# Four output buffers in place of two in the last pass of a vision-tower layer kernel

**Trace summary.** How to read it: one execution, slowest core, us unless ns; L and a number is a source line. 1 busy time by engine, 2 the same in 40 slices (tenths; PEclk the granted TensorE clock), 3 DMA queues, 4 the chain that set the end, 5 groups by cost and what they waited for, 6 DMA issues and landing times. The chain is left out here.

```text
span 2436.6 us, 54739 instructions
## 1 busy us (share of the span) xinstructions
PE 2119.7 (87%) x20464; PEld 1449.9 (60%) x20464; DVE 1750.1 (72%) x3873; ACT 1377.1 (57%) x2556; POOL 973.0 (40%) x937
## 2 busy tenths in 40 slices
PE   2989899898998989989898998989986688999982
PEld 1656566565665656656565565665653466777761
DVE  3667858778587785867958679586785657666871
ACT  2556655566555665656656565555654555665650
POOL 4133342534425344253442534425332346434663
PEclk9999999999999999999999999999997799999995
DMA  4000100101001010010100101001002223336869
GB/s 144 21 21 27 35 33 15 47 27 45 29 15 47 27 43 32 15 46 27 47 27 21 40 27 47 27 21 40 8 28 78 90 86 115 115 108 176 261 207 237
DMA packets 77189, 152.42 MB, mean 63 GB/s; under 512 B 9420, under 2 KB 52728, under 8 KB 73480
## 3 DMA queue, kind: packets, MB, share of 16 engines
q1 hardware_dynamic: 61896, 107.83, 14.6%
q0 software_dynamic: 15040, 41.11, 4.7%
HBM read 88.39 MB, written 60.51 MB: 61 GB/s over the span
## 5 line engine op out<-in xcount | busy, mean ns | idle before, releaser
L395 PE MATMUL bank<-x_h,wah 128*128 128x384 f16 x1056 | 352.8, 334 | 10.9 <-DVE x_l L1016 8.5
L396 PE MATMUL bank<-x_l,wah 128*128 128x384 f16 x1056 | 351.6, 333 | 0.0
L397 PE MATMUL bank<-x_h,wal 128*128 128x384 f16 x1056 | 350.4, 332 | 0.0
L910 ACT ACTIVATE full<-bank,col 128x384 f32<-128x384 f32 x384 | 218.7, 583 | 122.8 <-PE bank L397 120.1
L669 POOL TENSOR_TENSOR hid_l<-full,hid_h 128x384 f16<-128x384 f32 x192 | 187.4, 983 | 205.3 <-ACT hid_h L912 205.1
L395 PE MATMUL bank<-hid_h,wah 128*128 128x384 f16 x768 | 251.7, 328 | 17.8 <-issue 11.9
L397 PE MATMUL bank<-hid_h,wal 128*128 128x384 f16 x768 | 251.8, 328 | 0.0
L396 PE MATMUL bank<-hid_l,wah 128*128 128x384 f16 x768 | 251.8, 328 | 0.0
L1449 POOL DMA_INDIRECT chosen_rows<-ey,goes_to x156 | 155.3, 996 | 213.7 <-ACT ey L1560 181.6
L660 POOL TENSOR_TENSOR pat_l<-raw,pat_h 128x2304 f16<-128x2304 f32 x24 | 110.1, 4586 | 269.3 <-ACT pat_h L905 269.1
L1684 DVE TENSOR_SCALAR clipped<-bank,job_b 128x256 f32<-128x256 f32 x312 | 136.3, 478 | 105.8 <-ACT eh_h L1551 105.0
(11 more groups left out here) (304 smaller groups left out, 6387.7 us busy)
## 6 DMA issues: line engine op xcount, KB each, us to landing
raw<-patches SPq DMA_DIRECT2D x24, 1152.0 KB, 5.1
xs<-sorted_rows SPq DMA_DIRECT2D x78, 258.0 KB, 2.9
yt<-chosen_rows SPq DMA_DIRECT2D x32, 576.0 KB, 5.4
residual_dram<-hin SPq DMA_DIRECT2D x24, 384.0 KB, 2.7
staged<-residual_dram SPq DMA_DIRECT2D x32, 288.0 KB, 5.8
out<-ob SPq DMA_DIRECT2D x16, 289.0 KB
staged<-layer_weights SPq DMA_DIRECT2D x6, 768.0 KB, 4.4
out<-ob SPq DMA_DIRECT2D x16, 288.0 KB
```

Of the source, the lines that this page charges most:

```text
L395: pe.matmul(o, wh, xh, start=(k == 0), stop=False)
L396: pe.matmul(o, wh, xl, start=False, stop=False)
L397: mm = pe.matmul(o, wl, xh, start=False, stop=(k == len(terms) - 1))
L910: a = act.activation(f, o[:, 0:N], ACT.Gelu_apprx_tanh, bias=bias(col, "ff1", m), scale=INV)
```

**Starting point.**

| | us |
|---|---|
| median of 3 runs | 2436.01 |
| lowest, highest | 2433.05, 2441.89 |
| the profiled execution's own time | 2438.83 |
| its span in the profile | 2436.6 |
| PE busy | 2119.7 (87% of the span) |
| DVE busy | 1750.1 (72%) |
| ACT busy | 1377.1 (57%) |
| POOL busy | 973.0 (40%) |
| DMA, mean over the span | 63 GB/s |

**Computes.**

```python
h = tokenizer(x)                                  # 16 images, 576 patches, width 256
h = concatenate([cls_tok, h], axis=1)             # 577 tokens an image
h = h + mingru2(layernorm(h))                     # two recurrent layers: gate, candidate
n = layernorm(h)
top_w, top_i = top_k(softmax(relu(n @ r1 + b1) @ r2 + b2), 2)   # 6 experts, 2 chosen
w = softmax(top_w)
out = h + sum(w[k] * expert[top_i[k]](n) for k in (0, 1))       # expert: three products
```

**Change tried.** The two output buffers `ob` of the last pass, which had memory of their own, are replaced by four. They lie in `gate`, `forget`, `soft` and `cand`, the recurrence's buffers of 128 x 2 x 384 floats each, of which the first 289 columns of each half are used. Fold h writes and stores buffer h % 4, each buffer has its own semaphore, and DVE waits for the store of fold h - 4 where it waited for that of fold h - 2.

```diff
-ob = sb(third, "ob", [P, 2, M, 3 * QUARTER + 1])
+ob = [x[:, :, 0:3 * QUARTER + 1] for x in (gate, forget, soft, cand)]
...
-out_stored = [sem("out_stored%d" % b) for b in range(2)]
+out_stored = [sem("out_stored%d" % b) for b in range(4)]
...
-sp.dma_start(out[:, :, a:a + 3 * QUARTER + 1 - odd], ob[:, odd, :, odd:]).then_inc(out_stored[odd], 16)
+sp.dma_start(out[:, :, a:a + 3 * QUARTER + 1 - odd], ob[h % 4][:, :, odd:]).then_inc(out_stored[h % 4], 16)
...
-for b in range(2):
-    sp.wait_ge(out_stored[b], 16 * (HALVES // 2))
+for b in range(4):
+    sp.wait_ge(out_stored[b], 16 * (HALVES // 4))
...
-if j >= 2:
-    dve.wait_ge(out_stored[odd], 16 * image)
+if j >= 4:
+    dve.wait_ge(out_stored[j % 4], 16 * (j // 4))
...
-    dve.tensor_copy(ob[:, 0, :, 0:1], oc[:, :, image:image + 1])
+    dve.tensor_copy(ob[j % 4][:, :, 0:1], oc[:, :, image:image + 1])
...
-    d = dve.tensor_tensor(ob[:, odd, m, 1:], o[:, 0:3 * QUARTER], rl[:, j % LEFT_RING, m, :], ALU.add)
+    d = dve.tensor_tensor(ob[j % 4][:, m, 1:], o[:, 0:3 * QUARTER], rl[:, j % LEFT_RING, m, :], ALU.add)
```

**After the run.** The edit hardly moved the run time (-0.26%).

| | before | after |
|---|---|---|
| median, us | 2437.82 (14 runs) | 2432.48 (14 runs) |
| lowest to highest, us | 2433.05 to 2441.89 | 2428.04 to 2436.01 |
| ratio, 95% interval | | 0.9974 (0.9965 to 0.9984) |
| span of the profiled execution, us | 2436.6 | 2431.4 |
| stretch from the last issue of L1449 to the end, us | 63.1 | 57.3 |

What follows compares the result with a forecast made beforehand. The prediction took the DMA engines to bound the last twelve folds. Filling the end's gaps wins at most 5.4 us, 2 us of tail stay: about 3 us, to 2433 us, 8 times in 10 between 2427 and 2439 us.

Steps and rivals of the forecast that it cites:

- DVE's 39.2 us of waits for stores are not 39 us to win: Last twelve folds: DVE's waits for stores from ob, 23.4 us before adds and 15.8 us before copies, only show queued bytes.
- The DMA engines bound the stretch: Last twelve folds: DMA is the bound, its share 1.06 at 253 and 279 GB/s from 2382 to 2400 us.
- A store let out earlier makes each load land later: Last twelve folds: stores share the engines with loads of 576 and 288 KB a fold, and four buffers move the same bytes.
- the prediction's strongest way to the other side: Four stores in flight slow the loads feeding POOL, stride slows stores: 3% on 50 us, ending at about 2437.5 us.
- the longer row stride: Output buffers: rows of 384 columns in place of 289 make each store a little slower.
- The gaps at the end are worth about 3 us: Last two stretches: 2.97 MB at 265 GB/s takes 11.2 us, not 16.6; 5.4 us at most, less a 2 us tail.
- the sum: The forecast's gain at the end: 5.4 us at most at 265 GB/s, 2 us of tail stay, about 3 us won.
- the tail behind the last add: End of the kernel: the last store must still issue and land; of 3 us, an estimated 2 us stay.
- The time to win lies only in the last two stretches: Only 10.0 us at share 0.77 and 6.6 us at 0.38 can gain; nothing is won in folds ahead of 2360 us.
- Only DMA time that is not full can be won: On the path that sets the end, gains come only where the DMA share is not full.

**Why the prediction was right, and which of its steps failed.**

The kernel was forecast at 2433 us, no change beyond 0.5%, as most likely, with a gain of about 3 us. It took 2432.48 us, 0.9974 (0.9965 to 0.9984) of the kernel before. Part of the nearness is chance: the first three runs of the kernel before had a median of 2436.01 us, all fourteen 2437.82 us. The gain itself, 6.3 us by the ratio and 5.9 us in the trace, is twice what was forecast.

The main cause: in the last twelve folds DVE may now write a fold's output while the stores of the three folds before are still under way; it waited for the store two folds back. The DMA engines move the same 14.6 MB in 57.3 us where they took 63.1 us, from the last issue of the indirect store to the end. With the four buffers kept and only the wait put back to the store two folds earlier, the stretch took 63.6 us and the kernel 0.9998 (0.9986 to 1.001) of the time before. With four buffers in rows of the old length it took 57.7 us and 0.9974. So it is how far back DVE waits, not the memory. What the runs do not separate is the stores from the loads. Late adds also held back SyncE's next loads, with 22.8 us of waits before against 1.6 us after, and no run lets the loads go early with two buffers.

- **DVE's 39.2 us of waits for stores are not 39 us to win: right.** They fell to 9.8 us, by 29.4 us, and the stretch by 5.9 us. With eight buffers they fell to nothing, and the stretch by 0.4 us more. The wait had mostly moved: DVE's waits for PE rose from 0.8 to 24.0 us, and POOL, which had waited 24.2 us for DVE's adds and 10.8 us for loads, now waits 29.9 us for loads.
- **The DMA engines bound the stretch: right for four buffers, only nearly for two.** With 3.5 MB of residual loads left out of the last twelve folds, the stretch lost 11.7 us with four buffers (12 us expected at 285 GB/s) but 9.3 us with two, and there the share of DMA dropped to 0.91 to 0.97. Two buffers were also a lock.
- **A store let out earlier makes each load land later: right.** The 576 KB loads took 5.7 us before and 9.4 us after. That did not make the kernel slower, as the prediction's strongest way to the other side had it: the bytes per time went up, and the longer row stride, its other reason, changed nothing that can be seen (57.3 us with it, 57.7 without).
- **The gaps at the end are worth about 3 us: right in size, with two misses in it that pull opposite ways.** With four stores allowed for the last four folds alone the stretch took 60.5 us, 2.6 us less than before, and the kernel 0.999 (0.9982 to 0.9999). Part of this is rate, which the sum held fixed at 265 GB/s: it was 296 GB/s once the four were let go. And the tail behind the last add, of which 2 us were to stay, stayed whole: 3.1 us (2431.4 - 2428.3), where it had been 3.0.
- **The time to win lies only in the last two stretches: this step failed.** The sum took the windows ahead of 2420 us as full at 265 GB/s and put nothing for them. With four stores allowed the same part moved 290 GB/s, from 2390 to 2420 us, against 270; with eight 295; with rows of the old length 300. Held to two it moved 264, and 266 where only the last four folds were let go. So the missing term is the folds ahead of the end: 3.3 us (60.5 - 57.3), or 2.9 us when counted from POOL's first add of the twelve. The 20 GB/s in these 30 us are 0.6 MB, 2.1 us at 285 GB/s; the rest is not assigned.
- **Only DMA time that is not full can be won: right for most of it, not for all.** The same 10497 packets kept the engines busy for 55.6 us before and 54.4 us after (share times length of the stretch). So 1.2 of the 5.9 us is packets that took less time, and 4.7 us is DMA time that was not full. Part of that lay in windows that had passed for full.

The last two points can be read from the windows. From 2390 to 2420 us the mean share was 1.04 before (1.06, 1.00 and 1.05) and 1.07 after, so these windows were some 3% short of the fullest ones. The rest of the rise from 270 to 290 GB/s is more bytes at the same share: 260 GB/s for a share of 1 before (270 / 1.04), 272 after (290 / 1.067), or 4.6%. Over the whole stretch, where both kernels move the same transfers, it is 2% (231 / 0.88 against 255 / 0.95). With the wait put back to two folds the engines were busy for 56.0 us (0.88 x 63.61), with rows of the old length for 53.1 us (0.92 x 57.72), with eight buffers for 54.0 us (0.95 x 56.85). So the packets' share of the gain is between 1 and 3 us. The Trainium skill, page "DMA: Bandwidth & Descriptors", section "Bandwidth", puts the fabric ceiling of SBUF's DMA ports at 435 GB/s and the HBM limit of a core at about 358 GB/s; the highest 10 us window seen here, 308 GB/s, lies below both, and only single slices of 1.2 us came over the lower one (376 GB/s in the changed kernel). Why a packet takes less time when more is in flight stays open.

One more thing is seen but was not tested by itself. The longest wait before, 7.9 us, is for the store of the fold ahead of the twelve. Its add began at 2371.5 us, yet the store was issued at 2384.19 us, since SyncE's program puts it behind the loads that follow the last jobs. Four buffers step over this wait. POOL's fourth add of the twelve then starts 12.4 us after the first in the kernel before and 10.2 us after it in the changed one (11.1 us with rows of the old length), so up to 2.2 of the 5.9 us may come from this one wait and not from the steady course of the folds. Whether an earlier issue of that store would have won them with two buffers is not known.

**What to carry to other kernels.**

A wait for a buffer's store in a stretch that is bound by DMA is mostly the bytes showing: expect the part of it back that fills gaps, plus a few per cent of rate, here 5.9 us of 39.2. Ask what else the late engine holds back; here it was the next loads. Do not take a DMA share near 1 as full (the fullest windows here read 1.07), and multiply share by length over the whole stretch, before and after, to part gaps from rate. More buffers than those that keep the engines full (here four; eight gave 0.4 us, within the spread) bring nothing, and where the bytes are cut, too few of them cost more (8.2 us in place of 5.9).

**What the runs showed of the hardware.**

The same share of DMA stood beside quite different rates: 1.06 with 253 GB/s in the kernel before, from 2382 us, and 1.05 with 295 GB/s where the residual loads were left out, from 2390 us. The mix of transfers in the two windows is not the same.

A copy of two elements a partition on DVE can take as long as a whole operation of POOL. Here are POOL and DVE in the timeline of the changed kernel:

```profile
2382.35 1.79 POOL L1455 TENSOR_TENSOR ys<-yt 96x768 f32<-96x768 f32 x1 [7.26 <-DMA staged<-residual_dram]
...
2389.82 1.80 POOL L1455 TENSOR_TENSOR ys<-yt 96x768 f32<-96x768 f32 x1 [2.25 <-DMA staged<-residual_dram]
```

```profile
2382.37 1.80 DVE L1701 COPY gate<-oc 128x2 f32<-128x2 f32 x1 [9.39 <-DMA staged<-residual_dram]
...
2389.84 1.80 DVE L1701 COPY soft<-oc 128x2 f32<-128x2 f32 x1 [0.50 <-DMA staged<-residual_dram]
```

The copies at 2398.65 and 2406.83 us, with POOL idle, took 0.17 us; the two shown start 0.02 us after POOL's add and end within 0.03 us of it. A third, at 2422.06 us, starts inside an add of POOL and takes 0.53 us; it too ends 0.03 us behind that add. The Trainium skill, page "SBUF — State Buffer", section "SBUF: two separate sides", says that VectorE and GpSimd share a pair of ports as an exclusive lock, which a GpSimd instruction holds from start to end and which a VectorE copy in float32 from SBUF to SBUF needs too. The trace agrees: 1.80 us beside 1.79. The adds that follow wait for PE anyway, so it cost nothing here.
